# Sixteen short stretches of sample products in place of eight, each behind layer terms, picks or transposes

**Profile.** The page is one execution under the profiler, slowest core; times in us unless marked ns, Lnnn a source line. Parts: engine busy times, 40 slices in busy tenths (PEclk is TensorE's granted clock), DMA queues, the critical chain, the costliest instruction groups (busy, mean ns, idle before and its releaser), DMA issues.

```text
span 369.3 us, 14367 instructions
## 1 busy us (share of the span) xinstructions
PE 329.5 (89%) x6258; PEld 311.0 (84%) x6258; DVE 235.5 (64%) x207; ACT 131.7 (36%) x286; POOL 251.9 (68%) x264
## 2 busy tenths in 40 slices
PE   0777476999999799999999999999999999998777
PEld 0666466998999698999989999999999999997766
DVE  4899546995469454796549763995479664960131
ACT  2365151342334223433334432343344333343212
POOL 6888777777777777777777777777777777770000
PEclk9999998999999899999999999999999999999989
DMA  6999723863446623565346733574457534611410
GB/s 177 268 272 258 170 84 101 174 151 82 104 100 162 114 69 89 140 135 111 84 109 163 124 78 85 142 147 101 92 127 143 108 87 104 167 55 27 66 41 0
DMA packets 53929, 44.42 MB, mean 120 GB/s; under 512 B 33235, under 2 KB 48080, under 8 KB 53906
## 3 DMA queue, kind: packets, MB, share of 16 engines
q1 hardware_dynamic: 44100, 26.98, 33.1%
q0 software_dynamic: 8192, 16.79, 18.2%
q10 hardware_dynamic: 1614, 0.31, 0.5%
HBM read 38.08 MB, written 5.98 MB: 119 GB/s over the span
## 4 chain that ended last, share of the span: by engine, by line
PE 72%; POOL 17%; issue 6%; DMA 4%; DVE 0%; ACT 0%; ACTq 0%; POOLq 0%
POOL rows L349 17%; PE ring_m L389 16%; PE ring_m L390 15%; PE gram L421 12%; PE ring_t L401 7%; PE ring_m L428 5%; PE ring_m L429 4%; PE ring_m L430 4%; DMA rows<-in_tbl,ids_all 3%; PE mlp L428 3%; PE mlp L429 2%; PE mlp L430 2%; DMA ids_all<-in_row_ids 0%; PE ring_t L428 0%; PE ring_t L429 0%
## 5 line engine op out<-in xcount | busy, mean ns | idle before, releaser
L349 POOL DMA_INDIRECT rows<-in_tbl,ids_all x256 | 251.0, 981 | 79.1 <-issue 74.4
L725 DVE TENSOR_TENSOR onehot<-idb,numbers 125x2048 fp32r<-125x2048 int32 (+1 forms) x88 | 184.7, 2134 | 33.0 <-PE ring_m L390 30.1
L389 PE MATMUL ring_m<-onehot,tab_hi 125*128 125x256 f32 x656 | 168.8, 295 | 15.3 <-DVE tab_lo L772 10.1
L390 PE MATMUL ring_m<-onehot,tab_lo 125*128 125x256 f32 x656 | 163.3, 287 | 0.0
L389 PEld LDWEIGHTS ring_m<-onehot,tab_hi 125*128 125x128 f32 x656 | 128.6, 196 | 16.7 <-issue 16.4
L390 PEld LDWEIGHTS ring_m<-onehot,tab_lo 125*128 125x128 f32 x656 | 128.7, 196 | 0.0
L555 ACT COPY et<-ring_t 128x512 f32<-128x512 f32 x64 | 42.2, 660 | 73.9 <-PE ring_t L401 73.7
L421 PE MATMUL gram<-et 128*27 128x27 f32 x4096 | 55.0, 195 | 7.9 <-issue 6.8
L421 PEld LDWEIGHTS gram<-et 128*27 128x27 f32 x4096 | 45.9, 107 | 18.7 <-issue 8.9
L401 PE MATMUL ring_t<-ident,rows 128*128 128x128 f32 x256 | 40.8, 282 | 10.8 <-DMA rows<-in_tbl,ids_all 10.0
L549 ACT COPY et<-ring_m 128x256 f32<-128x256 f32 x80 | 27.9, 410 | 51.7 <-PE ring_m L390 50.6
(11 more groups left out here) (70 smaller groups left out, 244.8 us busy)
## 6 DMA issues: line engine op xcount, KB each, us to landing
idb<-in_col_ids SPq DMA_DIRECT2D x80, 128.0 KB
scratch<-zc SPq DMA_DIRECT2D x28, 182.2 KB
stage<-in_tbl SPq DMA_DIRECT2D x10, 448.0 KB
rows<-in_tbl,ids_all POOLq DMA_INDIRECT x256
z<-scratch SPq DMA_DIRECT2D x16, 117.0 KB
dense_x<-in_r_dense_x SPq DMA_DIRECT2D x8, 128.0 KB
stage<-in_W_top SPq DMA_DIRECT2D x3, 256.0 KB
z<-scratch SPq DMA_DIRECT2D x7, 104.0 KB
```

The costliest lines, as they stand in the source:

```text
L349: pool.indirect_dma_start(out=rows[:, t, k, :], out_offset=None, in_=tables[f], in_offset=bass.IndirectOffsetOnAxis(ap=ids_all[:, b, t, k: ...
L389: nc.tensor.matmul(out, tab_hi[0:ROWS, FIRST[j] + k, :], chosen[:, k - c, :], start=(k == 0), stop=False)
L390: last = nc.tensor.matmul(out, tab_lo[0:ROWS, FIRST[j] + k, :], chosen[:, k - c, :], start=False, stop=(k == CHUNKS[j] - 1))
L725: nc.vector.tensor_tensor(unit_slots(i).rearrange("p n (s r) -> p n s r", r=WIDE), ids, row, ALU.is_equal).then_inc(onehot_ready, 1)
```

**Timings so far.**

| what | value |
|---|---|
| time, median of 3 runs (lowest, highest) | 369.93 us (366.97, 371.1) |
| profiled execution: time, span | 371.08 us, 369.3 us |
| TensorE multiplication busy | 329.5 us, 89% |
| GpSimd busy | 251.9 us, 68% |
| gathers, line 349: 256 instructions | 251.0 us busy, 981 ns each, 79.1 us idle before them, 74.4 of it issue |
| sample products, line 421: 4096 instructions | 55.0 us busy, 7.9 us idle before them |
| the chain of waits, by engine | PE 72%, POOL 17%, issue 6%, DMA 4% |

**Computes.**

```python
e = jnp.stack([tbl_f[ids[:, f]] for f in range(26)], axis=1)      # written out in the original
combined = jnp.concatenate([e, r_dense_x[:, None, :]], axis=1)     # (2048, 27, 128)
z = jnp.einsum('bfd,bgd->bfg', combined, combined)[:, triu_i, triu_j]
h = jnp.concatenate([z, r_dense_x], axis=1)
h = jnp.maximum(h @ W_top1 + b_top1, 0.0)                          # 479 -> 512
h = jnp.maximum(h @ W_top2 + b_top2, 0.0)                          # 512 -> 256
y = h @ W_top3                                                     # 256 -> 1
```

**Modification.** A stretch of products becomes 16 samples instead of 32, so that a block has sixteen. One term stands ahead of the first of two stretches and two ahead of the second; in the second half of the stretches two chunks of the next block's first pick also stand ahead of each first one. All four groups of transposes of a block's second half lie behind the first four pairs of stretches, and the first half's groups one step later. The next block's second pick moves to the end of the block. Layer 1 writes to other banks for that, and ScalarE's order follows.

```diff
-            banks = [ring_m[1], ring_m[0], *(ring_t if last_block(b) else (ring_m[1], ring_m[0]))]
+            banks = [ring_m[1], ring_m[0], *ring_t] if last_block(b) else [ring_m[1], mlp, ring_m[1], ring_t[0]]
...
+        BATCHES, PARTS = 2 * TL * GU, 4
...
-        TURNS = {1: (0, 0), 3: (0, 1), 5: (0, 2), 7: (0, 3), 8: (1, 0), 9: (1, 1)}
+        TURNS = {2: (0, 0), 4: (0, 1), 6: (0, 2), 8: (0, 3)}
+        TURNS_FIRST = {4: (0, 0), 6: (0, 1), 9: (0, 2), STEPS: (0, 3)}
...
-            def pick_rows(b, j):
+            def pick_chunks(b, j, first, n):
...
+            def pick_rows(b, j):
+                pick_chunks(b, j, 0, CHUNKS[j])
...
-                for k in range(half * GS // 2, (half + 1) * GS // 2):
+                for k in range(part * GS // PARTS, (part + 1) * GS // PARTS):
...
-                for j in range(1, STEPS):
-                    if j in TURNS:
-                        transpose_rows(b, *TURNS[j])
-                    pick_rows(b, j)
+                for j in range(2, STEPS + 1):
+                    if j in turns:
+                        transpose_rows(b, *turns[j])
+                    if j < STEPS:
+                        pick_rows(b, j)
                 if behind:
                     wait_for_layer1(b - 1)
-                for n in range(2 * TL * GU):
-                    if n in (2, 3):
+                first = 0
+                for n in range(BATCHES):
+                    for r in range(2):
+                        if r == 0 and n >= TU and not last_block(b):
+                            pick_chunks(b + 1, 0, 2 * (n - TU), 2)
+                        share = 0 if last_block(b) and n >= TU else 1 + r
+                        if behind:
+                            mlp_terms(b - 1, first, share)
+                            first += share
+                        products(b, n // (2 * GU), n // 2 % GU, n % 2 * 2 + r)
+                    if n < TU:
                         transpose_rows(b, 1, n)
-                    if behind:
-                        mlp_terms(b - 1, share * n, share)
-                    products(b, n // (2 * GU), n // 2 % GU, n % 2)
                 if last_block(b):
-                    mlp_terms(b - 1, share * 2 * TL * GU, L1_TERMS + L2_TERMS - share * 2 * TL * GU)
+                    mlp_terms(b - 1, first, L1_TERMS + L2_TERMS - first)
                 else:
-                    pick_rows(b + 1, 0)
+                    pick_rows(b + 1, 1)
                 if behind:
                     layer3(b - 1)
```

More of the change, by code:

```diff
@@ L370, in _ @@
         def _(pe):
-            def pick_rows(b, j):
[L372 to L381, removed]
+            def pick_chunks(b, j, first, n):
+                if first == 0:
+                    if j == 0 and not early(b, 1):
+                        pe.wait_ge(picked_copied, b * PAIR)
+                    if j % 2 == 0 and j >= 4:
+                        pe.wait_ge(picked_copied, b * PAIR + j // 2 - 1)
+                    if early(b, 1):
+                        pe.wait_ge(hi_ready, UNITS_UPTO[j])
+                        pe.wait_ge(lo_ready, UNITS_UPTO[j])
                 out = ring_m[(j // 2) % 2][:, (j % 2) * C:(j % 2 + 1) * C]
-                for i, (unit, c, n) in enumerate(TABLE_UNITS):
+                for i, (unit, c, m) in enumerate(TABLE_UNITS):
                     if unit != j:
                         continue
-                    pe.wait_ge(onehot_ready, b * NU + i + 1)
                     chosen = unit_slots(i)
-                    for k in range(c, c + n):
+                    for k in range(max(c, first), min(c + m, first + n)):
+                        if k == c:
+                            pe.wait_ge(onehot_ready, b * NU + i + 1)
                         nc.tensor.matmul(out, tab_hi[0:ROWS, FIRST[j] + k, :], chosen[:, k - c, :], start=(k == 0), stop=False)
@@ L391, in pick_rows @@
                                                 start=False, stop=(k == CHUNKS[j] - 1))
-                    last.then_inc(onehot_used, 1)
+                        if k == c + m - 1:
+                            last.then_inc(onehot_used, 1)
+            def pick_rows(b, j):
+                pick_chunks(b, j, 0, CHUNKS[j])
             def transpose_rows(b, t, u):
@@ L403, in transpose_rows, with products @@
                 last.then_inc(rows_transposed, 1)
-            def products(b, t, u, half):
-                if half == 0:
+            def products(b, t, u, part):
+                if part == 0:
                     pe.wait_ge(transposed_copied, transposed(b, t))
@@ L422, in products @@
                                                 one, one[:, 0:F], start=True, stop=True)
-                if half == 1:
+                if part == PARTS - 1:
                     last.then_inc(products_ready, 1)
@@ L444, in layer1 @@
                 if i == 0 and not last_block(b):
[L445 to L450, removed]
+                    if o == 0:
+                        pe.wait_ge(picked_copied, (b + 1) * PAIR + PAIR - 1)
+                    elif o == 1 and not early(b, 1):
+                        pe.wait_ge(y_ready, b)
+                    elif o == 2:
+                        pe.wait_ge(h1_lo_ready, b * L1_UNITS + 1)
+                    elif o == 3:
+                        pe.wait_ge(transposed_copied, transposed(b + 1, 1) - 1)
                 x_hi, x_lo = (z_hi[0:n, k, :], z_lo[0:n, k, :]) if k < ZC else (dense_hi[:, :], dense_lo[:, :])
@@ L461, in layer2 @@
                         pe.wait_ge(products_copied, NB * TL * GU)
-                    elif not early(b, 1):
-                        pe.wait_ge(y_ready, b)
+                    else:
+                        pe.wait_ge(h1_lo_ready, b * L1_UNITS + 2)
                 if o == 0:
@@ L503, in one_block @@
                 behind = not early(b, 1)
-                share = 1 if last_block(b) else (L1_TERMS + L2_TERMS) // (2 * TL * GU)
-                for j in range(1, STEPS):
-                    if j in TURNS:
-                        transpose_rows(b, *TURNS[j])
-                    pick_rows(b, j)
+                turns = TURNS if behind else TURNS_FIRST
+                for j in range(2, STEPS + 1):
[3 more added lines that the diff above has]
+                        pick_rows(b, j)
                 if behind:
                     wait_for_layer1(b - 1)
-                for n in range(2 * TL * GU):
-                    if n in (2, 3):
+                first = 0
[9 more added lines that the diff above has]
+                    if n < TU:
                         transpose_rows(b, 1, n)
-                    if behind:
-                        mlp_terms(b - 1, share * n, share)
-                    products(b, n // (2 * GU), n // 2 % GU, n % 2)
                 if last_block(b):
-                    mlp_terms(b - 1, share * 2 * TL * GU, L1_TERMS + L2_TERMS - share * 2 * TL * GU)
+                    mlp_terms(b - 1, first, L1_TERMS + L2_TERMS - first)
                 else:
-                    pick_rows(b + 1, 0)
+                    pick_rows(b + 1, 1)
                 if behind:
@@ L525, in _ @@
             pick_rows(0, 0)
+            pick_rows(0, 1)
             one_block(0)
@@ L631, in step @@
                     copy_dense(b)
-                if j in TURNS:
-                    copy_transposed(b, *TURNS[j])
+                turns = TURNS_FIRST if early(b, 1) else TURNS
+                if j in turns:
+                    copy_transposed(b, *turns[j])
                 if j == Z_STEP and not early(b, 1):
@@ L640, in finish @@
                 behind = not early(b, 1)
+                copy_transposed(b, 1, 0)
                 if behind:
                     relu1(b - 1, 0)
-                copy_transposed(b, 1, 2)
                 copy_products(b, 0, 0)
-                copy_transposed(b, 1, 3)
+                copy_transposed(b, 1, 1)
                 if behind:
                     relu1(b - 1, 1)
+                copy_transposed(b, 1, 2)
+                if behind:
                     relu1(b - 1, 2)
                 copy_products(b, 0, 1)
-                if behind:
+                copy_transposed(b, 1, 3)
+                if behind and not last_block(b):
+                    relu1(b - 1, 3)
+                copy_products(b, 1, 0)
+                if behind and not last_block(b):
+                    round_dense(b)
+                    relu2(b - 1)
+                copy_products(b, 1, 1)
+                if last_block(b):
+                    last_transfers(b)
                     relu1(b - 1, 3)
                     round_dense(b)
-                copy_products(b, 1, 0)
-                if behind:
                     relu2(b - 1)
-                copy_products(b, 1, 1)
+                    last_z(b)
                 if behind:
@@ L670, in last_z @@
                 load_z(act, ZC - 1)
[L672 to L687, removed]
             for i in range(NU):
@@ L693, in _ @@
             round_dense(0)
-            for j in range(NU - LEAD, NT):
-                step(0, j)
```

(4 more changed lines are left out.)

**After the run.** The kernel now needs 4.7% more time.

The changed kernel is slower: 386.8 us median (385.22 to 387.69, four runs) against 369.26 us (366.97 to 371.1) of the kernel before. The ratio is 1.0473, with a 95% interval from 1.0403 to 1.0544. The profiled executions span 383.4 and 369.3 us.

A forecast was written before the change was run, and what follows sets the result against it. TensorE was taken to set the pace at 40.19 us per block, GpSimd's gathers nearly tied; +5 for five blocks, -3 for gather waits and -1 for the last block gave about +0.6 on 369.9: 370.5 us, between 365 and 376.

The forecast's parts named there:

- The cost of a stretch: On TensorE around each stretch of products: 0.21 us lost beyond its work, so eight more stretches cost 1.7 us per block.
- The starvation that is won back: Some stretches on TensorE run long, 0.99 us against 0.75; half-length ones should lose most of 0.9 us per block.
- The added waits: Shorter way from last layer term to layer 3, and last transposed group's copy just before its products: may add 0.3 us.
- Net about +1 us per block: Stretch costs and added waits less starvation saved: about +1 us per block, +5 us over five blocks.
- The gathers: Second half's transposes come later in the block, so TensorE's 10.0 us of waits for gathers shrink by 2 to 4 us.
- one late gather: The gather that landed 7.14 us after its issue; its wait on TensorE was above all to shrink.
- the wait at the last transposes of block 1: What remains of TensorE's gather waits was to turn into a wait at this place; no separate size given.
- The last block: Its products were to end at about the same time or 1 us earlier; 1 us was taken off.
- +5, -3 and -1: Five blocks' net loss, gather waits saved and last block's gain, summed to about +0.6 us on 369.9.
- 32 gathers at 1.27 us: GpSimd's gathers of one block, put at 40 us beside TensorE's 40.19 us block, so the two nearly tied.
- The way to a slower kernel: The kernel ending slower by over 1%, given chance 0.33.

**Why the prediction was wrong.**

The main cause is the number of stretches. With all else of the change kept and only the products put together into eight stretches again, the kernel took 370.8 us instead of 386.8; with the sixteen stretches alone, put into the kernel before, it took 379.5 against 369.3 us. Twenty-four stretches took 393.9 us. Of the 3.0 us that a middle block loses, the sixteen stretches with the waits they bring make 2.0, and waits for VectorE's one-hot matrices the rest. The prediction saw the cost of a stretch and came out at 370.5 us all the same, because it made the net loss of a block 1 us where it was 3.0, and took 1 us off for a last block that lost 2.3.

**The cost of a stretch: right, a little small.** It was said that eight more stretches cost 0.21 us each beyond their work, 1.7 us per block. Measured, two stretches of 32 multiplications cost 1.12 us and one of 64 without starvation 0.88: 0.24 each, 1.9 us.

**The starvation that is won back: right.** Some long stretches of products ran longer than others for the same work, and 0.9 us per block was to be won back from that. The surplus of the long stretches was 0.87 us in a middle block, and short stretches showed none.

**The added waits: a term that was mis-sized.** They were put at 0.3 us, for the shorter way to layer 3 and the copy of the last transposed group. The one that counted was not named: with one layer term ahead of the first stretch instead of three, TensorE stands there 0.5 us per block until ScalarE has copied the last picked rows. With two terms ahead instead of one, in the kernel before with sixteen stretches, the loss was 7.5 us instead of 10.2. Together with 0.2 us at layer 3 the waits are about 0.8 us (an estimate: the first stretch starts 0.57 us late), and 1.9 - 0.9 + 0.8 gives 1.8 us, against 2.0 measured with the stretches alone (42.1 to 42.3 us per block against 40.15).

**The step that was missing: VectorE's cycle.** "Net about +1 us per block" went by TensorE alone. Moving the second pick ahead of layer 3 brings TensorE to the fourth table one pick sooner after layer 3, but VectorE begins this table's comparisons only behind layer 3's terms. It then works from 238.61 to 255.69 us of the trace almost without a pause, and TensorE waits 0.68 us for its last table. With the comparisons halved in the loop the block fell from 43.15 to 42.2 us and the kernel to 381.7 us. That is the last 0.95 of the 3.0 us; why it is 0.27 more than the wait itself stays open.

Putting the products back into eight stretches returned more in the changed kernel (16 us) than sixteen stretches cost in the kernel before (10 us). In a middle block that is 2.7 against 2.0 us. Most of this difference is starvation (an estimate from the distances between starts): in the changed kernel's order eight long stretches reach their next items in 5.8 us of a block in sum, instead of 6.3, so splitting them wins back 0.5 us less. Moreover, sixteen stretches in the kernel before also shortened its block 2, by 2.3 us (44.6 to 42.3, counted from 0); the wait of 2.7 us for a gather that lay in it was gone there too.

**The gathers: the gain came, but not where it was looked for.** 2 to 4 us were taken off, because the second half's transposes come later, and "above all" for one late gather. In the kernel before TensorE waited 2.7 us for that gather, in block 2 (blocks are counted from 0):

```profile
126.89 1.12 PE L401 MATMUL ring_t<-ident,rows 128*128 128x128 f32 x4 [2.71 <-DMA rows<-in_tbl,ids_all]
```

Of the other 7.3 us of such waits 6.5 lay in block 0. All of them are absent after, and the wait at the last transposes of block 1 that was expected in their place did not show. In block 0 other waits took their place: those for one-hot matrices rose there from 5.1 to 8.5 us and those for copies of gathered rows from 0.7 to 2.9. TensorE came to the third table's pick of block 1, which stands behind the same work in both kernels, 0.3 us later than before. From there on the gain is seen. From one such pick to the next, blocks 1 and 2 took 41.27 and 44.61 us before, 1.1 and 4.5 us more than the blocks that follow (40.14); after, they took 42.37 and 43.04, no more than the others (43.1). Of these 5.6 us 3.5 had shown as waits for gathers. In the changed kernel with eight stretches block 2 took 40.5 us. So this term was too small rather than too large, and it hid a part of the loss.

**The last block: wrong by 3.3 us.** Its products were expected to end at the same distance or 1 us earlier, and 1 us was taken off. From its third table's pick to the last copy of products it took 36.0 us instead of 31.8; the rest of the kernel then gave 1.9 us back, so that 2.3 were lost. The order is what costs here, more than the number of stretches: with eight stretches again in the changed kernel this stretch of time was 34.9 us, with sixteen stretches alone in the kernel before 32.1. In the changed order no layer terms stand between the products of the last block's second half, and these 256 multiplications took 6.0 us, with gaps of 0.7 and 2.2 us in which they waited for nothing that the profile shows. What causes the gaps stays open.

**The sum.** +5, -3 and -1 make +1 and not +0.6, and 32 gathers at 1.27 us are 40.7 us and not 40; neither slip matters here. The way to a slower kernel lay inside the same sum: four blocks lost 3.0 us each, 12 us, where 1 us each had been taken, and the gain at the start was no match for that.

**What to carry to other kernels.**

Count the borders between kinds of TensorE work, not the busy time: the products were busy 6.8 us per block before and 6.9 after, while sixteen stretches cost a block 2 us more, and the distance from the last item ahead to the second one behind showed it. A stretch that runs long is worth splitting only if what it loses is more than the new borders cost (here 0.9 us was won per block, and 1.9 paid). When work moves across a point at which another engine starts over, add up that engine's work from there to the next meeting, since a pace that was hidden may set the time. When less work stands ahead of a consumer, ask whose copy that work had hidden. And compare two kernels at points that stand behind the same work: here a step that had a pick moved ahead of it made the start look 2 us worse than it was.

**What the runs showed of the hardware.**

A stretch of 128x27 products into four strips of a bank, between 256-column multiplications of the full array, cost 0.44, 0.50, 0.56 and 0.88 us for 16, 24, 32 and 64 multiplications. From 16 to 32 that is 7.5 ns for each more, which leaves about 0.32 us that belongs to the borders and not to the work (an estimate from the first three; from 32 to 64 it is 10 ns for each, so a stretch of 64 split in two costs 0.24 us more). Ahead of a stretch, its first multiplication and its weight load start together 0.21 us after the last long one, where long ones follow at 0.12; behind it, the first long one again starts with its own load, and its successor comes 0.22 us later.

The Trainium skill, TensorEngine Tiling (Array Packing), section Key Properties, says that a change of the tiling mode, not of the tile, drains TensorE. The trace agrees: in the changed kernel the first weight load of a stretch (230.44 us) and the first one behind it (230.80) started with their own multiplications and not under work of the other kind, while between long ones the load runs 0.12 us ahead, and from picks to transposes of the full array 0.10 us. How much of the 0.24 us is the change of mode itself no run here takes apart.

Bursts of 64 such multiplications took between 0.67 and 0.92 us up to the next item in one middle block of the kernel before, the same work each time; bursts of 32 took 0.35 to 0.38 us in the middle blocks of the changed kernel.
